# Graph block of 16 batches on one core: a new instruction order, warm products in the outer batches, fewer z on VectorE

**Profile.** The page is one execution under the profiler, slowest core; times in us unless marked ns, Lnnn a source line. Parts: engine busy times, 40 slices in busy tenths (PEclk is TensorE's granted clock), DMA queues, the critical chain, the costliest instruction groups (busy, mean ns, idle before and its releaser), DMA issues.

```text
span 316.5 us, 7454 instructions
## 1 busy us (share of the span) xinstructions
PE 280.4 (89%) x2234; PEld 209.2 (66%) x2234; DVE 262.3 (83%) x870; ACT 230.5 (73%) x403; POOL 168.5 (53%) x263
## 2 busy tenths in 40 slices
PE   8398989899999899999599999999999998784943
PEld 8245665768777678668377877777777868562633
DVE  4676899998998799989459988989989888997672
ACT  2447547979888798979457797898688976687740
POOL 2037117386868657868428665587867472431000
PEclk9759999999999999999879999999999999999697
DMA  7955401576669294875954546559373644525754
GB/s 208 288 183 161 157 3 36 99 201 128 174 86 262 55 243 84 228 139 133 177 141 93 134 86 186 101 114 245 110 166 76 128 100 68 120 45 103 124 107 106
DMA packets 95037, 42.72 MB, mean 135 GB/s; under 512 B 69906, under 2 KB 86804, under 8 KB 94996
## 3 DMA queue, kind: packets, MB, share of 16 engines
q1 hardware_dynamic: 93696, 41.96, 57.5%
q10 hardware_dynamic: 1300, 0.27, 0.5%
HBM read 21.24 MB, written 4.19 MB: 80 GB/s over the span
## 4 chain that ended last, share of the span: by engine, by line
PE 51%; DMA 13%; DVE 10%; issue 8%; ACT 6%; POOL 6%; SPq 4%; ACTq 1%; DVEq 0%; POOLq 0%
DMA probT<-prob_parts 10%; PE gnn_b L964 8%; PE gnn_a L964 6%; PE gnn_c L1003 3%; PE value_ps L1083 3%; PE value_ps L1088 3%; PE value_ps L1085 3%; PE gnn_c L1014 3%; PE score_ps L1068 3%; POOL prob_parts L361 3%; PE gnn_b L1042 3%; PE gnn_b L1040 3%; PE score_ps L1074 2%; PE score_ps L1070 2%; PE score_ps L1063 2%
## 5 line engine op out<-in xcount | busy, mean ns | idle before, releaser
L361 POOL TENSOR_TENSOR prob_parts<-prob,prob_parts 128x512 f16<-128x512 f32 x56 | 65.3, 1167 | 63.4 <-ACT prob_parts L505 62.9
L505 ACT ACTIVATE prob_parts<-score,exp_bias 128x512 f16<-128x512 f32 x64 | 45.8, 715 | 9.2 <-DMA probT<-prob_parts 9.1
L1083 PE MATMUL value_ps<-h_hi,probT 128*128 128x130 f16 x256 | 37.1, 224 | 14.4 <-DMA probT<-prob_parts 11.8
L499 ACT ACTIVATE prob<-score,exp_bias 128x512 f32<-128x512 f32 x64 | 46.0, 719 | 3.3 <-DVE exp_bias L796 3.3
L786 DVE CUSTOM_DVE_ANT_0 score<-score_ps,t 128x512 f32<-128x512 f32 x64 | 43.0, 681 | 2.9 <-ACT t L491 2.7
L491 ACT ACTIVATE t<-score_ps 128x512 f32<-128x512 f32 x64 | 37.1, 595 | 8.2 <-PE score_ps L1074 5.5
L1068 PE MATMUL score_ps<-h3T_hi,g3T_hi 128*128 128x512 f32 x64 | 38.5, 602 | 2.2 <-DVE h3T_lo L764 2.2
L1083 PEld LDWEIGHTS value_ps<-h_hi,probT 128*128 128x128 f16 x256 | 24.7, 99 | 21.4 <-DMA probT<-prob_parts 13.5
L1085 PE MATMUL value_ps<-h_lo,probT 128*128 128x130 f16 x256 | 37.0, 223 | 0.0
L435 ACT ACTIVATE unmask<-adj_in 128x1024 bf16<-128x1024 int32 x32 | 33.7, 1053 | 0.5 <-PE score_ps L1074 0.4
L329 POOL TENSOR_SCALAR z<-x_in,neg_mean,rstd 128x128 f32<-128x128 f32 x56 | 29.2, 535 | 1.0 <-POOL rstd L319 0.8
(11 more groups left out here) (106 smaller groups left out, 744.1 us busy)
## 6 DMA issues: line engine op xcount, KB each, us to landing
adj_in<-in_adj SPq DMA_DIRECT2D x64, 256.0 KB, 3.5
x_in<-in_x SPq DMA_DIRECT2D x16, 256.0 KB, 3.3
out<-y_out SPq DMA_DIRECT2D x16, 256.0 KB, 2.8
probT<-prob_parts SPq DMA_TRANSPOSE x64, 3.2
w_root_sb<-in_L_gnn_w_root ACTq DMA_DIRECT2D x2, 64.0 KB, 3.2
w_rel_sb<-in_L_gnn_w_rel ACTq DMA_DIRECT2D x2, 64.0 KB, 4.2
a_cols<-in_L_gnn_a ACTq DMA_DIRECT2D x4, 0.5 KB, 6.3
b_rows<-in_L_gnn_b ACTq DMA_DIRECT2D x2, 0.5 KB
```

What stands on the lines that cost most here:

```text
L361: nc.gpsimd.tensor_tensor(prob_parts[t % 2][:, NODES:2 * NODES], prob[t % 2][:], prob_parts[t % 2][:, 0:NODES], ALU.subtract).then_inc(s_p ...
L499: nc.scalar.activation(prob[t % 2][:], score[n % 3][:], ACT.Exp, scale=-1.0, bias=exp_bias[b % 2][:, t:t + 1]).then_inc(s_prob, 1)
L505: nc.scalar.activation(prob_parts[t % 2][:, 0:NODES], score[n % 3][:], ACT.Exp, scale=-1.0, bias=exp_bias[b % 2][:, t:t + 1]).then_inc(s_p ...
L1083: nc.tensor.matmul(value_ps[t % 2][:, 0:VCOLS], probT[t][:, j, :], h3_hi[b % 2][:, j, :], start=(j == 0), stop=False)
```

**Starting point.**

| what | value |
|---|---|
| median of 3 runs | 319.31 us (317.76 to 319.39) |
| profiled execution: its time, its span | 318.33 us, 316.5 us |
| TensorE matmul busy | 280.4 us (89%) |
| VectorE busy | 262.3 us (83%) |
| ScalarE busy | 230.5 us (73%) |
| GpSimd busy | 168.5 us (53%) |
| mean granted TensorE clock | 0.956 |
| DMA | 42.72 MB, mean 135 GB/s |

**Task.**

```python
h = jnp.maximum(_layernorm(x), 0.0)
mask_aug = (adj == 1);  deg = jnp.maximum(mask_aug.sum(axis=1), 1.0)
def conv(x, w_rel, w_root, b):                 # relation 0 is empty here
    agg = einsum('bij,bid->bjd', mask_aug, x) / deg
    return x @ w_root + b + agg @ w_rel[1]
h = elu(conv(h, w_rel1, w_root1, b1))
x = x + elu(conv(h, w_rel2, w_root2, b2))
h = jnp.maximum(_layernorm(x), 0.0)
scores = where(adj == 1, leaky_relu(einsum('bid,bjd->bij', h * a_0, h), 0.2), NEG_INF)
x = x + einsum('bij,bjd->bid', softmax(scores), h)
```

**Patch.** All five lists (SyncE's DMA queue, GpSimd, ScalarE, VectorE, TensorE) come in a new order; the work of each step stays. `z1` of batch 1 and `z2` of batches 1 and 14 go from VectorE to GpSimd. `scale_w` waits for the two matrices that it scales, on a semaphore of their own. `keep_warm` takes a bank, and 9 products stand in batches 0 and 1 (bank value_ps0) and 43 in the last three (bank gnn_c). Of the lists, the two ends of TensorE's and the start of VectorE's after the change are shown.

```diff
-WEIGHTS = 5 + KINDS
+WEIGHTS = 3 + KINDS
-Z1_ON_DVE = (0, 1,)
-Z2_ON_DVE = (0, 1, 14, 15,)
+Z1_ON_DVE = (0,)
+Z2_ON_DVE = (0, 15,)
...
-            for dst, src in ((w_root1_sb, w_root1), (w_rel1_sb, w_rel1[RELATION]),
-                             (w_root2_sb, w_root2), (w_rel2_sb, w_rel2[RELATION])):
+            for dst, src in ((w_root1_sb, w_root1), (w_rel1_sb, w_rel1[RELATION])):
+                act.dma_start(dst[:], src).then_inc(s_weights1, 16)
+            for dst, src in ((w_root2_sb, w_root2), (w_rel2_sb, w_rel2[RELATION])):
                 act.dma_start(dst[:], src).then_inc(s_weights, 16)
...
             def scale_w():
-                dve.wait_ge(s_weights, WEIGHTS * 16)
+                dve.wait_ge(s_weights1, 32)
...
-            stats1_of(0); mean_var1_of(0); z1_of(0); scale_w(); mask_of(0); h_lo_of(0); stats1_of(1); deg_of(0)
-            inv_deg_of(0); mean_var1_of(1); stats1_of(2); stats1_of(3); mean_var1_of(2); z1_of(1); mask_of(1)
+            stats1_of(0); mean_var1_of(0); z1_of(0); scale_w(); mask_of(0); h_lo_of(0); deg_of(0); inv_deg_of(0)
+            stats1_of(1); mean_var1_of(1); mask_of(1); split_b2(); scale_a(); agg1T_of(0); deg_of(1)
...
-            def keep_warm(products):
+            def keep_warm(products, bank=value_ps[0]):
                 for _ in range(products):
-                    nc.tensor.matmul(value_ps[0][:, 0:P], ident[:], ident[:], start=True, stop=True)
+                    nc.tensor.matmul(bank[:, 0:P], ident[:], ident[:], start=True, stop=True)
...
-            zT_of(0); degrees_of(0); inv_deg_bc_of(0, (s_degmax, 1)); agg1_of(0, (s_invbc, 1))
-            root1_of(0, (s_hT, 1)); degrees_of(1, (s_agg1T, 1)); rel1_of(0); inv_deg_bc_of(1, (s_degmax, 2))
-            agg1_of(1, (s_invbc, 2)); y1_of(0); zT_of(1, (s_y1T, 1)); degrees_of(2, (s_agg1T, 2))
+            degrees_of(0); zT_of(0); inv_deg_bc_of(0, (s_degmax, 1)); keep_warm(3); agg1_of(0, (s_invbc, 1))
+            root1_of(0, (s_hT, 1)); keep_warm(3); degrees_of(1, (s_agg1T, 1)); rel1_of(0)
+            inv_deg_bc_of(1, (s_degmax, 2)); keep_warm(3); agg1_of(1, (s_invbc, 2)); zT_of(1, (s_y1T, 1))
...
-            h3T_of(14, (s_h3Tlo, 14), (s_g3Tlo, 14)); value_of(13, 0); value_of(13, 1); score_of(14, 0)
-            score_of(14, 1); score_of(14, 2); score_of(14, 3); value_of(13, 2); value_of(13, 3)
-            h3T_of(15, (s_h3Tlo, 15), (s_g3Tlo, 15)); score_of(15, 0); score_of(15, 1); score_of(15, 2)
-            score_of(15, 3); value_of(14, 0); value_of(14, 1); value_of(14, 2); value_of(14, 3); value_of(15, 0)
-            value_of(15, 1); value_of(15, 2); value_of(15, 3)
+            h3T_of(14, (s_h3Tlo, 14), (s_g3Tlo, 14)); keep_warm(3, gnn_c); value_of(13, 0); value_of(13, 1)
+            score_of(14, 0); score_of(14, 1); score_of(14, 2); score_of(14, 3); value_of(13, 2); value_of(13, 3)
+            keep_warm(7, gnn_c); h3T_of(15, (s_h3Tlo, 15), (s_g3Tlo, 15)); keep_warm(10, gnn_c); score_of(15, 0)
+            score_of(15, 1); score_of(15, 2); value_of(14, 0); score_of(15, 3); value_of(14, 1); value_of(14, 2)
+            keep_warm(12, gnn_c); value_of(14, 3); value_of(15, 0); keep_warm(9, gnn_c); value_of(15, 1)
+            keep_warm(2, gnn_c); value_of(15, 2); value_of(15, 3)
```

More of the change, by code:

```diff
@@ L266, in _ @@
[L266 to L275, removed]
@@ new lines, in _ @@
+            load_adj(6, 0); load_adj(6, 1); load_adj(6, 2); load_adj(6, 3); transpose_of(1, 0)
+            transpose_of(1, 1); transpose_of(1, 2); transpose_of(1, 3); load_x(7); load_adj(7, 0)
+            load_adj(7, 1); load_adj(7, 2); load_adj(7, 3); transpose_of(2, 0); transpose_of(2, 1); store(0)
+            store(1); transpose_of(2, 2); transpose_of(2, 3); load_x(8); load_adj(8, 0); load_adj(8, 1)
+            load_adj(8, 2); load_adj(8, 3); transpose_of(3, 0); transpose_of(3, 1); store(2); load_x(9)
@@ new lines, in _ @@
+            load_adj(9, 0); load_adj(9, 1); transpose_of(3, 2); transpose_of(3, 3); load_adj(9, 2)
+            load_adj(9, 3); transpose_of(4, 0); transpose_of(4, 1); transpose_of(4, 2); load_x(10); store(3)
+            transpose_of(4, 3); load_adj(10, 0); load_adj(10, 1); load_adj(10, 2); load_adj(10, 3)
+            transpose_of(5, 0); transpose_of(5, 1); transpose_of(5, 2); load_adj(11, 0); transpose_of(5, 3)
+            load_x(11); load_adj(11, 1); load_adj(11, 2); load_adj(11, 3); transpose_of(6, 0)
@@ new lines, in _ @@
+            transpose_of(6, 1); transpose_of(6, 2); store(4); load_adj(12, 0); load_adj(12, 1); load_x(12)
+            transpose_of(6, 3); transpose_of(7, 0); load_adj(12, 2); store(5); load_adj(12, 3)
+            transpose_of(7, 1); transpose_of(7, 2); load_x(13); transpose_of(7, 3); load_adj(13, 0)
+            load_adj(13, 1); load_adj(13, 2); load_adj(13, 3); store(6); transpose_of(8, 0); transpose_of(8, 1)
+            transpose_of(8, 2); transpose_of(8, 3); load_x(14); transpose_of(9, 0); load_adj(14, 0); store(7)
@@ new lines, in _ @@
+            load_adj(14, 1); transpose_of(9, 1); load_adj(14, 2); load_adj(14, 3); transpose_of(9, 2)
+            transpose_of(9, 3); load_x(15); transpose_of(10, 0); transpose_of(10, 1); store(8); load_adj(15, 0)
+            load_adj(15, 1); load_adj(15, 2); load_adj(15, 3); transpose_of(10, 2); transpose_of(10, 3)
+            transpose_of(11, 0); store(9); transpose_of(11, 1); store(10); transpose_of(11, 2)
+            transpose_of(11, 3); transpose_of(12, 0); transpose_of(12, 1); transpose_of(12, 2)
@@ L378, in _ @@
[L378 to L381, removed]
+            rstd1_of(0); rstd1_of(1); z1_of(1); rstd1_of(2); z1_of(2); rstd1_of(3); z1_of(3); rstd2_of(0)
@@ new lines, in _ @@
+            rstd1_of(4); z1_of(4); rstd2_of(1); prob_lo_of(0, 0); z2_of(1); prob_lo_of(0, 1); rstd1_of(5)
+            prob_lo_of(0, 2); z1_of(5); prob_lo_of(0, 3); rstd2_of(2); z2_of(2); prob_lo_of(1, 0)
+            prob_lo_of(1, 1); rstd1_of(6); prob_lo_of(1, 2); prob_lo_of(1, 3); z1_of(6); rstd2_of(3); z2_of(3)
+            prob_lo_of(2, 0); prob_lo_of(2, 1); rstd1_of(7); prob_lo_of(2, 2); prob_lo_of(2, 3); z1_of(7)
+            rstd2_of(4); z2_of(4); prob_lo_of(3, 0); rstd1_of(8); prob_lo_of(3, 1); z1_of(8); prob_lo_of(3, 2)
@@ new lines, in _ @@
+            rstd2_of(9); z2_of(9); prob_lo_of(8, 0); prob_lo_of(8, 1); rstd1_of(13); prob_lo_of(8, 2)
+            prob_lo_of(8, 3); rstd2_of(10); z2_of(10); z1_of(13); prob_lo_of(9, 0); prob_lo_of(9, 1)
+            rstd1_of(14); prob_lo_of(9, 2); prob_lo_of(9, 3); rstd2_of(11); z2_of(11); z1_of(14)
+            prob_lo_of(10, 0); prob_lo_of(10, 1); rstd1_of(15); prob_lo_of(10, 2); prob_lo_of(10, 3)
+            rstd2_of(12); z2_of(12); prob_lo_of(11, 0); z1_of(15); prob_lo_of(11, 1); prob_lo_of(11, 2)
@@ L384, in batch @@
+            prob_lo_of(11, 3); prob_lo_of(12, 0); rstd2_of(13); z2_of(13); prob_lo_of(12, 1); prob_lo_of(12, 2)
+            prob_lo_of(12, 3); rstd2_of(14); z2_of(14); prob_lo_of(13, 0); prob_lo_of(13, 1); prob_lo_of(13, 2)
+            prob_lo_of(13, 3); rstd2_of(15)
             def batch(i):
@@ new lines, in _ @@
+            h_hi_of(3); e2_of(1); hT_of(3); t4_of(0, 0); t4_of(0, 1); h_hi_of(4); exp_of(0, 0); t4_of(0, 2)
+            t4_of(0, 3); y1_hi_of(2); e1T_of(3); h3_hi_of(1); exp_of(0, 1); h3T_hi_of(1); g3T_hi_of(1)
+            exp_of(0, 2); unmask_of(4, 0); e2_of(2); hT_of(4); t4_of(1, 0); inv_deg_bc_of(4); exp_of(0, 3)
+            t4_of(1, 1); unmask_of(4, 1); h_hi_of(5); t4_of(1, 2); y1_hi_of(3); exp_of(1, 0); t4_of(1, 3)
+            h3_hi_of(2); exp_of(1, 1); unmask_of(5, 0); h3T_hi_of(2); g3T_hi_of(2); e1T_of(4); exp_of(1, 2)
@@ new lines, in _ @@
+            e2_of(3); exp_of(1, 3); t4_of(2, 0); unmask_of(5, 1); inv_deg_bc_of(5); t4_of(2, 1); y1_hi_of(4)
+            exp_of(2, 0); h_hi_of(6); hT_of(5); t4_of(2, 2); t4_of(2, 3); h3_hi_of(3); exp_of(2, 1)
+            unmask_of(6, 0); h3T_hi_of(3); g3T_hi_of(3); exp_of(2, 2); e1T_of(5); e2_of(4); exp_of(2, 3)
+            t4_of(3, 0); t4_of(3, 1); unmask_of(6, 1); t4_of(3, 2); inv_deg_bc_of(6); hT_of(6); y1_hi_of(5)
+            t4_of(3, 3); unmask_of(7, 0); exp_of(3, 0); h_hi_of(7); h3_hi_of(4); unmask_of(7, 1); exp_of(3, 1)
@@ new lines, in _ @@
+            h3T_hi_of(4); g3T_hi_of(4); e2_of(5); e1T_of(6); t4_of(4, 0); exp_of(3, 2); exp_of(3, 3)
+            inv_deg_bc_of(7); h_hi_of(8); t4_of(4, 1); t4_of(4, 2); t4_of(4, 3); y1_hi_of(6); exp_of(4, 0)
+            hT_of(7); h3_hi_of(5); exp_of(4, 1); unmask_of(8, 0); g3T_hi_of(5); h3T_hi_of(5); exp_of(4, 2)
+            e2_of(6); e1T_of(7); inv_deg_bc_of(8); exp_of(4, 3); unmask_of(8, 1); t4_of(5, 0); t4_of(5, 1)
+            hT_of(8); y1_hi_of(7); t4_of(5, 2); exp_of(5, 0); exp_of(5, 1); t4_of(5, 3); unmask_of(9, 0)
@@ new lines, in _ @@
+            h3_hi_of(6); h_hi_of(9); exp_of(5, 2); e1T_of(8); h3T_hi_of(6); g3T_hi_of(6); unmask_of(9, 1)
+            e2_of(7); exp_of(5, 3); inv_deg_bc_of(9); t4_of(6, 0); y1_hi_of(8); h_hi_of(10); hT_of(9)
```

(107 more changed lines are left out.)

262 lines of the change are left out of this document (59 added, 203 removed).

**Estimate beforehand.** The prediction took the middle to be bound by TensorE's products, with gains only at the two ends: -4.1 us at the start, -5.5 us at the end, +2.0 us of costs, -7.6 us in all, or 311.7 us, between 306.5 and 317.5 us.

**Effect.** The edit saved 4.6% of the run time.

| | before | after |
|---|---|---|
| median (lowest to highest), 4 runs each on one chip | 318.53 us (316.19 to 319.39) | 304.19 us (302.73 to 305.29) |
| profiled execution: time, span | 318.33, 316.5 us | 304.92, 303.1 us |
| TensorE, VectorE, GpSimd busy | 280.4, 262.3, 168.5 us | 285.3, 258.7, 177.2 us |
| mean granted TensorE clock | 0.956 | 0.993 |

After takes 0.954 of the time of before (95% interval 0.949 to 0.960), 14.3 us less. TensorE is busy longer, with the 52 warm products added, and its clock is higher.

A forecast was written before the change was run, and what follows sets the result against it.

The forecast's parts named there:

- The middle, counted as nothing: From 80 to 260 us: TensorE bound by its products, at most 6 us of gaps to win, none counted.
- The fear of the prediction: Middle: the new order opens gaps of 0.8 us in each of 13 batches, 10.4 us, giving 322 us; slower had chance 0.10.
- The start, forecast -4.1 us: Start: 2.5 us from earlier scaling and mask plus 1.6 us from the first aggregation, passed on by the middle.
- 2.5 us for an earlier scaling and mask: Start, VectorE: a semaphore for the two matrices removes most of a 2.95 us wait for the last attention vector.
- 1.6 us for a first aggregation at full clock: Start, TensorE: without the long pause, both halves of the first aggregation leave half pace, 1.86 us against 1.06 us per four products.
- The end, forecast -5.5 us: End: 2.7 and 1.3 us from the clock, 1.5 us from z of batch 14, not all on the last chain.
- a price of 2.0 us: Costs: 1.5 us for warm products delaying released steps at the end, half a microsecond for z on GpSimd.
- The 4.0 us for the clock: End: warm products hold the clock, so scores of batch 15 lose 2.7 us and the last values 1.3 us.
- The 1.5 us for z of batch 14: End: z leaves VectorE, where it delays agg2T of batch 15, for which TensorE waits 1.85 us; 1.5 us counted.
- The price of the warm products: End: 43 products at 0.33 us each are 14 us to fit into gaps; 1.5 us charged for delayed steps.

**Why the prediction was wrong: the middle was taken for full.**

The prediction forecast 7.6 us less, within 306.5 to 317.5 us; the kernel takes 304.19 us against 318.53 us, 14.3 us less. The direction was right. For the two ends together the prediction had 7.6 us, and the profiles of one execution each show 7.9 us, in part by luck, since their terms were off both ways. For the middle it had nothing, and there the profiles show 5.6 us: that is the miss.

**The main cause.** The new order and the other parts together make the gain, each in its own stretch. In the old order the other parts alone (the semaphore, z on GpSimd, the warm products) took 0.990 (0.986 to 0.994) of the time before; the new order alone 0.982 (0.976 to 0.988); both 0.954 (0.949 to 0.960), more than the two gains added. By the profiles, from before to after the start is 3.1 us shorter, the middle 5.6 us, the end 4.8 us. The order alone made the middle 6.6 us shorter, the end 0.1 us, and the start 1.6 us longer; the other parts alone made the start 2.9 us shorter, the middle 0.2 us, and the end 0.9 us longer. The end needs both. (The same kernel's stretches differ by 1 to 3 us from execution to execution; the ratios do not rest on them.)

**The middle, counted as nothing: the step that failed.** The prediction read TensorE busy 173.86 of 180 us at clock 0.98 as a middle bound by its products, allowed the order at most 6 us of gaps, and then gave it none. It left out what half clock hides: 0.02 of 180 us is up to 3.6 us more, an estimate from these two numbers, and the rows put all of it in one place, as the clock is 1.00 from 80 to 155 us and from 164 to 260 us. There a transposing DMA issued behind five loads and a store took 7.85 us, against 3.2 us in the median; TensorE stood 3.93 us and then worked at clock 0.50, which counts as fully busy. With this one DMA moved ahead of four loads and a store, and nothing else, the kernel before took 0.986 (0.982 to 0.990) of its time, 4.5 us less, at clock 1.00 in that stretch. From batch 7 to 8, where the wait lay, it took 15.9 us instead of 21.1 us, and the kernel after takes 16.3 us. So most of what the middle gave lies in this place. Its size is not fixed: with the other parts in the old order the same DMA, behind the same transfers, took 4.96 us and TensorE waited 1.95 us. The fear of the prediction, that the new order would open gaps in the middle batches, did not come true: TensorE's idle time there fell from 6.1 to 4.4 us.

The Trainium skill, "DMA: Bandwidth & Descriptors", section "Queues, rings and completion order", says that each DMA engine consumes one issuer's descriptors in ring order. The trace agrees: the transposition behind the loads landed after 7.85 us, the median one after 3.2 us. With the move it landed after 3.1 us, and the next one, then behind four of the loads and the store, after 6.52 us. No run separates waiting for a turn from sharing the engines' bandwidth.

The Trainium skill, "TensorE: Matmul & The Clock Gate", section "HAM oscillation", says that waits for DMA between bursts of products throttle TensorE. The trace agrees: after the 3.93 us wait the granted clock was 0.50, and four products of an aggregation took 2.69 us, where the next four took 1.13 us.

**The start, forecast -4.1 us: 3.1 us came, one part was too large.** The prediction had 2.5 us for an earlier scaling and mask and 1.6 us for a first aggregation at full clock. The mask came 2.9 us earlier and the second aggregation of batch 0 started 3.1 us earlier. Putting the late scaling back into the kernel after gave 308.62 us, ratio 0.970 (0.962 to 0.978), 1.6% above the change; three of its four executions took 307.70 us or more and one 305.27 us, so the middle mostly passes the start on. The 1.6 us for a full clock came only in part, and elsewhere: from the start of the first aggregation to the root product it is 3.12 us instead of 3.37 us, since its first half still took 1.91 us; the root product takes 0.85 us to the next step instead of 1.70 us. That is 1.1 us.

**The end, forecast -5.5 us with a price of 2.0 us, -3.5 us net: 4.8 us came; the terms were off.**
- The 4.0 us for the clock (2.7 for the scores of batch 15, 1.3 for the last values) were too much. Without the 43 warm products at the end the scores ran at 0.65, yet the kernel after took only 305.56 us, 0.5% more, with overlapping intervals, and from conv2 of batch 15 to the end 38.9 instead of 37.9 us. The trace shows where the rest went: without them TensorE stood 2.76 us before the last value product of batch 14, for an output that frees its bank, where with them it stood 0.46 us; the product itself started at 291.71 and 291.49 us.
- The 1.5 us for z of batch 14 were about right in the new order: conv2 of batch 15 follows its aggregation after 3.5 us instead of 5.5 us. With the order alone it was 6.1 us, behind a wait of 2.38 us for VectorE. In the old order with the other parts it was 3.5 us too, but the rest of the end took that gain back.
- The price of the warm products, 0.33 us each, was read from the 20 products at the start. At the end, at full clock, twelve took 2.89 us, 0.24 us each; in the old order, behind a wait of 3.17 us, the same twelve took 4.52 us, 4.36 us of it on the last chain, and the stretch from the scores to the end was 26.7 us against 23.5 us. With the first value product and the first output of batch 14 moved ahead (and the DMA move above) it was 22.0 us.

**What the order holds beyond these places.** The other parts with these two moves took 0.971 (0.963 to 0.978); the remaining 1.6% to the change was not taken apart. The profile shows the middle longer by 3.9 us (239.5 against 235.6 us), with waits for transposed tiles in it; which of the many other moves brings it, and how much of it is the spread between executions, stays open.
